# Every second block load of the early steps issued from ScalarE's own DMA queue

**Profile.** The page is one execution under the profiler, slowest core; times in us unless marked ns, Lnnn a source line. Parts: engine busy times, 40 slices in busy tenths (PEclk is TensorE's granted clock), DMA queues, the critical chain, the costliest instruction groups (busy, mean ns, idle before and its releaser), DMA issues.

```text
span 935.0 us, 8776 instructions
## 1 busy us (share of the span) xinstructions
PE 819.5 (88%) x2756; PEld 506.8 (54%) x2756; DVE 633.4 (68%) x930; ACT 501.6 (54%) x618; POOL 109.9 (12%) x119
## 2 busy tenths in 40 slices
PE   0077797798798898999999999999999999999995
PEld 0033242243354464555656657576867777777774
DVE  0421521521644566574979899997979999999997
ACT  6353043033063280626363737378888777689872
POOL 2000000000000000000000000001010131335533
PEclk9999999999999999999999999999999999999998
DMA  8999999999999999999999999999999999998961
GB/s 361 421 421 421 422 420 422 420 420 421 422 418 421 422 420 421 420 421 421 422 420 420 408 422 411 423 381 422 418 421 420 421 418 418 405 396 306 373 243 45
DMA packets 56492, 372.82 MB, mean 399 GB/s; under 512 B 6400, under 2 KB 6400, under 8 KB 12544
## 3 DMA queue, kind: packets, MB, share of 16 engines
q1 hardware_dynamic: 56448, 372.27, 97.0%
HBM read 368.05 MB, written 4.19 MB: 398 GB/s over the span
## 4 chain that ended last, share of the span: by engine, by line
PE 49%; DMA 29%; DVE 15%; issue 3%; ACT 2%; SPq 1%; POOL 1%; POOLq 0%; DVEq 0%; ACTq 0%
DMA slot<-adj_dram 25%; PE prod L658 14%; DVE slot_r L757 9%; PE resident L658 8%; PE prod L671 6%; PE prod L673 6%; PE prod L675 6%; DMA slot<-flat_dram 4%; PE resident L671 3%; PE resident L673 3%; PE resident L675 3%; DVE acc L765 1%; DVE slot L839 1%; SPq L614 1%; DVE part L845 1%
## 5 line engine op out<-in xcount | busy, mean ns | idle before, releaser
L974 ACT ACTIVATE hi<-slot 128x1024 fp32r<-128x1024 f32 x218 | 221.9, 1050 | 165.2 <-DMA slot<-adj_dram 128.1
L757 DVE TENSOR_TENSOR slot_r<-slot,hi 128x1024 fp32r<-128x1024 f32 x218 | 260.1, 1226 | 59.0 <-ACT hi L974 58.4
L658 PE MATMUL prod<-slot,y 128*128 128x512 f32 x568 | 257.9, 600 | 28.3 <-DMA slot<-adj_dram 24.7
L983 ACT ACTIVATE slot<-slot 128x2048 f32<-128x2048 f32 (+3 forms) x122 | 172.2, 1413 | 154.1 <-DMA slot<-flat_dram 154.0
L658 PEld LDWEIGHTS prod<-slot,y 128*128 128x128 f32 x568 | 106.9, 191 | 158.0 <-issue 151.0
L765 DVE TENSOR_TENSOR acc<-acc,prod 128x512 f32<-128x512 f32 x151 | 101.5, 680 | 98.1 <-PE prod L658 94.2
L658 PE MATMUL resident<-slot,y 128*128 128x512 f32 x320 | 145.8, 596 | 21.0 <-DMA slot<-adj_dram 21.0
L673 PE MATMUL prod<-slot_r,y_hi 128*128 128x512 f32 x340 | 135.0, 397 | 0.0
L671 PE MATMUL prod<-hi,y_hi 128*128 128x512 f32 x288 | 124.9, 434 | 1.6 <-DVE slot_r L757 0.9
L675 PE MATMUL prod<-hi,y_lo 128*128 128x512 f32 x288 | 112.8, 392 | 0.0
L658 PEld LDWEIGHTS resident<-slot,y 128*128 128x128 f32 x320 | 58.7, 190 | 92.7 <-issue 91.2
(11 more groups left out here) (94 smaller groups left out, 756.5 us busy)
## 6 DMA issues: line engine op xcount, KB each, us to landing
slot<-adj_dram SPq DMA_DIRECT2D x256, 1024.0 KB, 15.1
slot<-flat_dram SPq DMA_DIRECT2D x87, 1024.0 KB, 13.7
y<-x_dram SPq DMA_DIRECT2D x16, 256.0 KB, 7.4
slot<-x_dram SPq DMA_DIRECT2D x16, 256.0 KB, 11.0
out_dram<-slot SPq DMA_DIRECT2D x16, 256.0 KB, 9.1
lam_sb<-lam_dram SPq DMA_DIRECT2D x1, 0.5 KB, 2.8
```

The costliest lines, as they stand in the source:

```text
L658: mm = pe.matmul(bank(x), y[:, p, k * D:(k + 1) * D], slots[b.slot][:, k * W:(k + 1) * W], start=(begins and done == 1), stop=(last and do ...
L757: nc.vector.tensor_tensor(slots_r[b.slot][:, cols], slots[b.slot][:, cols], hi_part(n, F32), ALU.subtract).then_inc(lo_ready, 1)
L974: nc.scalar.activation(hi_part(n), slots[b.slot][:, h * HALF:(h + 1) * HALF], ACT.Copy).then_inc(hi_ready, 1)
L983: ins = nc.scalar.activation(part_of, part_of, ACT.Copy, accum_out=flat_sum[:, b.r % 2, k, j:j + 1])
```

**Timings so far.**

| | us |
|---|---|
| median of 3 runs | 936.7 (936.48 to 937.16) |
| the profiled execution, its time | 936.84 |
| its span | 935.0 |
| PE busy | 819.5 |
| DVE busy | 633.4 |
| ACT busy | 501.6 |
| DMA | 372.82 MB, mean 399 GB/s |

**Task.**

```python
# x: 8192 x 128, adj: 8192 x 8192, float32; lambda_ is 1
lambda_max = 1.0 + jax.nn.relu(lambda_)
alpha = (2.0 * lambda_max - 2.0) / lambda_max
beta = 2.0 / lambda_max
Ak = alpha * I + beta * adj
row_sum = Ak.sum(axis=1)
d_inv_sqrt = jnp.power(row_sum, -0.5)
d_inv_sqrt = jnp.where(jnp.isinf(d_inv_sqrt), 0.0, d_inv_sqrt)
A = d_inv_sqrt[:, None] * Ak * d_inv_sqrt[None, :]
out = layernorm(x + A @ x)
```

**Change tried.** In steps -1 to 5 a block load with an odd number in the list of all loads, from number 7 on, is issued by ScalarE on its own DMA queue, if its slot's last user comes in the order of work ahead of the block that stands six loads earlier. ScalarE issues it when its own program has passed that earlier block, after a wait for the slot's last user. SyncE leaves these loads out and issues the rest as before. Slots, data and the order in which the engines use the blocks stay the same.

```diff
--- before.py
+++ after.py
@@ -31,6 +31,8 @@
 STATS_LAG = 4
 NORM_LAG = 9
 LOAD_US = 2.49
+SECOND_TO = 5
+SECOND_AHEAD = 6
 X_US = 0.62
 PLAIN_US = 1.71
 SPLIT_US = 1.395
@@ -71,7 +73,8 @@
         self.m = None
         self.halves = []
         self.slot = self.round = None
-        self.after_sum = self.after_flat = self.after_product = None
+        self.prev = None
+        self.second = False
 
 
 class Item:
@@ -387,6 +390,12 @@
         last = [None] * SLOTS
         rounds = [0] * SLOTS
         free = set(range(SLOTS))
+        step_of = {}
+        for st in self.steps:
+            for kind, e in st.order:
+                for b in [e] if kind == "sum" else e.blocks if kind == "mul" else []:
+                    step_of.setdefault(b, st.t)
+        self.issued_at = {}
         self.wide = self.y_late = None
         wide = {b for st in self.steps if st.t >= WIDE_FROM for x in st.items for b in x.blocks}
         self.epi, self.epi_before = [], []
@@ -396,7 +405,7 @@
         def freed(s):
             return self.release[last[s]] if last[s] else 0
 
-        for b in self.loads:
+        for i, b in enumerate(self.loads):
             if b in opening:
                 s = min(free, key=freed)
                 self.epi.append(s)
@@ -413,13 +422,11 @@
             s = min(free, key=freed)
             assert freed(s) < self.at[b]
             b.prev = last[s]
-            if last[s]:
-                if last[s].m is not None:
-                    b.after_product = 2 * last[s].m + 2
-                elif last[s].flat:
-                    b.after_flat = last[s].flat_no + 1
-                else:
-                    b.after_sum = last[s].sum_no + 1
+            if step_of[b] <= SECOND_TO and i % 2 and i >= SECOND_AHEAD:
+                ahead = self.loads[i - SECOND_AHEAD]
+                if freed(s) < self.at[ahead]:
+                    b.second = True
+                    self.issued_at.setdefault(ahead, []).append(b)
             rounds[s] += 1
             b.slot, b.round = s, rounds[s]
             last[s] = b
@@ -605,12 +612,10 @@
                 sp.dma_start(y[:, r % 2, :], x_rows[r * P:(r + 1) * P, :]).then_inc(x_loaded[r % 2], 16)
 
             def load(b):
-                if b.after_sum is not None:
-                    sp.wait_ge(summed, b.after_sum)
-                if b.after_flat is not None:
-                    sp.wait_ge(flat_summed, b.after_flat)
-                if b.after_product is not None:
-                    sp.wait_ge(multiplied, b.after_product)
+                if b.second:
+                    return
+                if b.prev:
+                    slot_free(sp, b.prev)
                 sp.dma_start(slots[b.slot][:, :], adj_block(b)).then_inc(slot_loaded[b.slot], 16)
 
             def load_own(e, x):
@@ -964,6 +969,13 @@
 
         @block.scalar
         def _(act):
+            def load_ahead(b):
+
+                for v in plan.issued_at.get(b, []):
+                    if v.prev:
+                        slot_free(act, v.prev)
+                    act.dma_start(slots[v.slot][:, :], adj_block(v)).then_inc(slot_loaded[v.slot], 16)
+
             def split_hi(b):
                 for h, n in b.halves:
                     wait_load(act, b)
@@ -1018,9 +1030,12 @@
                     if kind == "sum":
                         if e.flat:
                             flat_sums(e)
+                        load_ahead(e)
                     elif kind == "mul":
                         for b in e.blocks:
                             split_hi(b)
+                            if b.sum_no is None:
+                                load_ahead(b)
                     elif kind == "fold" and not held_sums[e]:
                         low_copy(e)
                     elif kind == "parts" and st.t < LAST - 1:
```

**Outcome.** The edit cost 0.95% of the run time.

The changed kernel takes 945.39 us (median of 4; 944.92 to 947.75) against 936.68 us, a ratio of 1.0095 (95% interval 1.0084 to 1.0107): 8.7 us slower. It lies outside the range of 928 to 941 us.

The account below looks back on a forecast made before the run. Up to step 5 transfers bound the kernel, with the DMA engines full, so only the rate could move the end: 936.7 us less about 1 us gives 935.7 us, range 928 to 941 us.

Parts of the forecast that it names:

- later landings don't add up, since the queue is deep and the engines stay full: Steps -1 to 5: loads take 19.2 us from issue to landing, some 7 loads deep, so later landings don't accumulate.
- two loads which share the engines land up to 2.5 us later: Block loads of steps -1 to 5: two loads sharing the DMA engines each land up to 2.5 us later than alone.
- the rate may rise a little: Transfers up to step 5: small packets run beside the other queue's data; 1% gives 4 us, about 1 us expected.
- ScalarE issues too late, for 943 us: Steps -1 to 5: ScalarE's waits delay second loads; ten TensorE waits of about 0.6 us make 943 us; slower, chance 0.26.
- about 80 loads move: Steps -1 to 5: of the first 167 of 343 block loads, about 80 move to ScalarE.
- The issues themselves: SyncE in steps -1 to 5: about 80 issues of 0.43 us leave its queue, which mostly waits for free slots.

**Why the prediction was wrong.**

**The main cause.** The second queue changed the order in which blocks land. While both queues held loads, each got half of the DMA engines' rate, one load of 1 MB in 5.0 us. ScalarE's queue was short and SyncE's long. In step 2 ScalarE's loads, blocks for products, landed 9 to 15 us after issue and SyncE's, mostly blocks for row sums, after 17 to 21 us. The last sum block of step 2 landed at 252.6 us, not 247.8 us. TensorE, which works in order, stood 4.80 us at the row sum and freed the slots for the next loads 4.7 us later. In the kernel before, the next load had been issued only 3.1 us ahead of the landing in front of it, so the DMA engines ran dry: 381 GB/s from 250 to 300 us, not 419 GB/s. The same pattern, smaller, stands in the trace at the end of step 3 (404 GB/s, not 421 GB/s, from 300 to 350 us); there it is read from the trace and was not tried alone. A third loss, at the end of step 5 (412 GB/s, not 420 GB/s, from 400 to 450 us), came behind ScalarE's loads, issued up to 15 us later than before. Missing transfers up to 450 us are worth 7.5 us of the 8.7 us: 4.5, 2.0 and 1.0 us. With only the 13 odd loads of step 2 moved, the kernel took 941.12 us, 4.4 us more than before, with 4.5 us of transfers missing between 250 and 300 us. With 34 loads moved in steps -1 to 1, it took 936.76 us, as before: no hole, no loss.

**That later landings don't add up, since the queue is deep and the engines stay full.** This is the step that failed. It took the depth from a median, 19.2 us from issue to landing between 100 and 300 us, and used it for every moment. At the end of step 2 the next load was issued 3.1 us before the one ahead of it had landed, and it is this smallest distance that counts, less the time until a load's packets flow: of the delay of 4.7 us about 1 us was absorbed (an estimate), as 3.7 us of transfers are missing from 262 to 267 us. Through steps 0 and 1 the claim held: the loads behind their ends were issued 4.6 us later than before, but there the distance had been 10.2 and 6.7 us, and no transfer was lost. Up to 300 us 4.5 us of transfers were missing.

**That two loads which share the engines land up to 2.5 us later.** The mechanism is right and the size wrong. It is 4.8 us on SyncE's queue, since one of ScalarE's loads landed ahead and most of a second one moved beside it, and it wasn't asked who waits for those blocks. When the even loads were moved instead, the sum blocks no longer held TensorE and the kernel took 941.04 us: half of the loss, now mostly through product blocks that landed 4 us late.

**That the rate may rise a little.** It didn't: 421 GB/s with one queue and with two, wherever transfers were always waiting. The gain of 1 us had no other source. By the Trainium skill, "DMA: Bandwidth & Descriptors", section "Issuing engines are not separate DMA queues", loads issued by different engines run on the same 16 DMA engines and interleave, and only the issuer's time is saved; the trace agrees, with 421 GB/s either way. By the Trainium skill, "DMA: Bandwidth & Descriptors", section "Queues, rings and completion order", each DMA engine takes turns between the queues that hold work; the trace agrees, with a landing every 5.0 us on either queue, the longer and the shorter.

**That ScalarE issues too late, for 943 us.** This was named as the way to the slower side. Its time is near the 945.4 us, but that is mostly luck: it isn't the mechanism of the first hole, where the loads that were missing at 262 us were SyncE's, waiting for slots, and ScalarE's loads did harm by landing too early. The late issue is real at the end of step 5: ScalarE, after a wait of 6.92 us for a landing of its own, issued one load at 418.8 us, which SyncE had issued at 403.9 us before, and it landed at 432.9 us, behind the load that follows it. The loss there was about 1.0 us. With the same loads issued four places ahead, not six, the kernel took 946.7 us. The hole at 262 us shrank (401 GB/s from 250 to 275 us, 341 GB/s in the changed kernel), and the one at 430 to 450 us grew (351 GB/s, not 399), behind two loads that ScalarE issued at 418 us.

**That about 80 loads move.** It was 67; no term of the sum hung on it.

**The issues themselves.** Taking them off SyncE gave nothing, as forecast: with 34 issues taken off it the kernel took 936.8 us, as before.

**What stays open.** The clock's share. In the changed kernel the granted clock was at half for 6.8 us from 255.6 us on, while and after TensorE waited; the row sum's matmuls took 1.13 us, not 0.63, and the 16 behind them 8.59 us, not 7.03: 2.1 us of the delay of 4.7 us passed through it. Without that part some 2.6 us of delay would be left, of which about 1 us is absorbed: still a hole, but perhaps half as large (an estimate, not shown). With small transposes put into TensorE's waits in the first steps the kernel took 945.4 us, no less than without, but its mean granted clock stayed at 0.986 to 0.990 (0.985 to 0.988 without them, 0.994 to 0.997 in the kernel before), so the half clock was not removed and its share wasn't measured. By itself it isn't the cause: the kernel with loads moved up to step 1 had three stretches of 3.4 us at half clock and lost nothing, and the kernel with the even loads moved lost 4.4 us with the clock at full from 153 us on. What the losses between 500 and 650 us are made of (about 1 us in all) was not followed up.

**What to carry to other kernels.**

Here one queue already filled the DMA engines, and a second one added no rate (421 GB/s with either); it changed who landed first, and loads in the shorter queue overtook those in the longer. Before loads are split by turns, look which consumer gets the even ones and which the odd ones, and whether one of them holds an engine that frees buffers for all. Judge how much lateness a kernel bears by the smallest distance between the issue of a load and the landing of the one before it (less the time until its packets flow), at the seams between steps, not by a median: here 3.1 us at the seam that broke, with a median of 19.2 us. And if an engine that computes also issues loads, look at what it waits for: here it issued some 15 us late.

**What the runs showed of the hardware that was not expected.**

- Two queues that both held loads of 1 MB got equal shares, though one was longer: a landing every 5.0 us on each, and 421 GB/s together, as with one.
- In the changed kernel the granted clock fell to half, 1.2 GHz, three times up to 300 us, for 3.4 to 6.8 us, each time during or just after a wait of TensorE of 3.8 to 5.0 us for a row sum. In the kernel before, where those waits aren't there, it stayed at 2.4 GHz from 59 to 926 us. Waits for a row sum aren't the only ones that it went with: in the kernel with the loads issued four places ahead it fell at 81 and at 156 us, during waits of 2.57 and 2.78 us of TensorE for a landing.
